# A recurrence, the routing behind it, sixteen experts and the final sum in one block

**Profile.** How to read it: one execution, slowest core, us unless ns; L and a number is a source line. 1 busy time by engine, 2 the same in 40 slices (tenths; PEclk the granted TensorE clock), 3 DMA queues, 4 the chain that set the end, 5 groups by cost and what they waited for, 6 DMA issues and landing times. The chain is left out here.

```text
span 1077.5 us, 15369 instructions
## 1 busy us (share of the span) xinstructions
PE 835.9 (78%) x4705; PEld 696.3 (65%) x4705; DVE 429.5 (40%) x1153; ACT 292.4 (27%) x797; POOL 336.0 (31%) x395
## 2 busy tenths in 40 slices
PE   6499899935989476665567592699999999999970
PEld 6356589822434266555556481699999999999960
DVE  0533234326554487888878227411111111111105
ACT  2011022200223344444443321033233233233210
POOL 1174012256664175444442000112222222222210
PEclk9999989965789767888868795599999999999995
DMA  8350079941110100000000010769989999999926
GB/s 274 112 200 34 0 255 348 351 134 39 40 39 1 41 1 1 1 1 0 0 0 0 1 60 24 269 236 340 339 346 338 340 346 339 339 355 336 342 86 234
DMA packets 75633, 176.18 MB, mean 164 GB/s; under 512 B 17758, under 2 KB 46768, under 8 KB 63568
## 3 DMA queue, kind: packets, MB, share of 16 engines
q1 hardware_dynamic: 65856, 149.95, 39.2%
q0 software_dynamic: 9744, 25.84, 6.8%
HBM read 150.98 MB, written 24.77 MB: 163 GB/s over the span
## 5 line engine op out<-in xcount | busy, mean ns | idle before, releaser
L547 PEld LDWEIGHTS b_hp<-b_xT,b_wa 128*128 128x128 f32 x1504 | 177.4, 194 | 4.1 <-issue 1.8
L587 ACT ACTIVATE b_hT<-b_hp,b_ba 128x128 f32<-128x128 f32 x376 | 102.1, 382 | 283.6 <-PE b_hp L547 283.6
L547 PE MATMUL b_hp<-b_xT,b_wa 128*128 128x128 f32 x1504 | 177.9, 277 | 1.2 <-DVE b_xT L599 1.2
L556 PE MATMUL b_yp<-b_wb,b_hT 128*128 128x256 f32 x752 | 169.9, 379 | 0.0
L556 PEld LDWEIGHTS b_yp<-b_wb,b_hT 128*128 128x128 f32 x752 | 139.3, 190 | 17.0
L649 POOL DMA_INDIRECT picked<-b_yo,b_dest x47 | 46.7, 994 | 246.0 <-DVE b_token L618 226.3
L1103 PE MATMUL pa<-rp,kq 128*128 128x128 f32 x384 | 66.6, 335 | 59.6 <-ACT rp L1203 46.3
L1103 PEld LDWEIGHTS pa<-rp,kq 128*128 128x128 f32 x384 | 60.1, 240 | 64.3 <-issue 50.4
L655 POOL DMA_INDIRECT b_xr<-tokens,b_token x47 | 45.3, 963 | 126.2 <-DVE b_token L618 112.1
L599 DVE COPY b_xT<-b_tp 128x256 f32<-128x256 f32 x47 | 19.9, 424 | 158.7 <-PE b_tp L536 158.7
L608 DVE TENSOR_TENSOR b_yo<-b_yp,b_bb 128x256 f32<-128x256 f32 x47 | 19.9, 424 | 146.8 <-PE b_yp L556 146.8
(11 more groups left out here) (273 smaller groups left out, 1281.0 us busy)
## 6 DMA issues: line engine op xcount, KB each, us to landing
b_wa<-in_W SPq DMA_DIRECT2D x47, 1024.0 KB
b_wb<-in_W SPq DMA_DIRECT2D x47, 1024.0 KB
a_wa<-in_W1e SPq DMA_DIRECT2D x39, 256.0 KB, 3.6
a_wb<-in_W2e SPq DMA_DIRECT2D x39, 256.0 KB, 4.7
b_bb<-in_b SPq DMA_DIRECT2D x47, 128.0 KB
rows<-zero SPq DMA_DIRECT2D x1, 4992.0 KB, 22.0
a_xr<-rows SPq DMA_DIRECT2D x39, 128.0 KB, 4.3
outs<-a_yo POOLq DMA_DIRECT2D x39, 128.0 KB, 4.1
```

The costliest lines, as they stand in the source:

```text
L547: last = nc.tensor.matmul(hp[b % 2][:, c // 4, c % 4, :], wa[b][:, k, c * P:(c + 1) * P], xT[b][:, k, :], start=(k == 0), stop=(k == KC - 1))
L556: last = nc.tensor.matmul(yp[b % 2][:, 0:D], hT[b][:, c, :], wb[b][:, c, :], start=(c == 0), stop=(c == C - 1))
L587: last = nc.scalar.activation(hT[b][:, c, :], hp[b % 2][:, c // 4, c % 4, :], ACT.Relu, bias=ba[b][:, c:c + 1])
```

**Timings so far.**

| quantity | before |
|---|---|
| median of 3 runs | 1083.38 us (1082.44 to 1085.0) |
| the profiled execution's own time | 1079.57 us |
| its span | 1077.5 us |
| PE busy | 835.9 us (78%) |
| DVE busy | 429.5 us (40%) |
| ACT busy | 292.4 us (27%) |
| POOL busy | 336.0 us (31%) |
| DMA moved | 176.18 MB, mean 164 GB/s |

**Reference program.**

```python
# x (2, 1024, 256); three stages, each on all tokens
q = cond_ref(x, cond)            # shared MLP + 8 experts (256 -> 256 -> 256), two chosen for each token
# attn_ref: token shift and projections give r, k, v, w (4 heads of 64), then over time
def step(S, inputs):
    rt, kt, vt, wt = inputs
    kv = kt[..., :, None] * vt[..., None, :]
    y = jnp.einsum('bhi,bhij->bhj', rt, S + u[None, :, :, None] * kv)
    S = wt[..., :, None] * S + kv
    return (S, y)
# y normalised in each head, then
x = x + yn @ W_o
# cond2_ref
u = gelu(cond @ W_proj + b_proj)
h = (u @ W_u)[:, None, :] + x @ W_e
# ffn_ref: 16 experts, two chosen for each token
logits = h @ Wr + br
probs = softmax(logits); topv, topi = top_k(probs, 2)
out = x + sum over the two chosen e of topv * (relu(h @ W1[e] + b1[e]) @ W2[e] + b2[e])   # hidden 1024
```

**Modification.** The hardware loop of the recurrence is written out. Each chunk's r, k, v and w are read in place. The rows of the conditioning vector are computed ahead of the first step, together with the product of the second half of the weight matrix and the router's weights. So a tile's h and its logits come from one turned tile of x. From the fourth tile on, each step carries those of three tiles earlier. The routing is cut into batches of 12, 2 and 2 tiles behind the last step. The clearing of semaphores moves to the end of GpSimd's stream of the stage before. Recurrence, routing, experts and combination become one block. The combination's reads are issued by two engines. The softmax's exponentials run ahead of the experts on ScalarE, and its sums just ahead of the combination.

```diff
-def recurrence(nc, d, t):
+def recurrence(nc, d, t, ctx):
...
-            step(0, 0, True, False)
-            with eng.Fori(0, (NJ - 2) // 2) as i:
-                step(2 * i + 1, 1, False, False)
-                step(2 * i + 2, 0, False, False)
-            step(NJ - 1, (NJ - 1) % 2, False, True)
+        for j in range(NJ):
+            step(j, j % 2, j == 0, j == NJ - 1)
...
+        def turn_x(n):
+            pe.wait_ge(o_taken, n + 1)
+            pe.wait_ge(kt_ready, min(n + 3, NT))
+            if n:
+                pe.wait_ge(xT_ready, n)
+            for k in range(KC):
+                last = nc.tensor.transpose(px[:, k * P:(k + 1) * P], t["x_tok"][:, tile_of(n), k * P:(k + 1) * P], t["ident"][:])
+            last.then_inc(x_turned, 1)
+
+        def hidden(n):
+            pe.wait_ge(xT_ready, n + 1)
+            if n:
+                pe.wait_ge(h_ready, n)
+            for k in range(KC):
+                nc.tensor.matmul(ph, xT[:, k, :], wmx[:, KC + k, 0:D], start=(k == 0), stop=(k == KC - 1))
+            for k in range(KC):
+                last = nc.tensor.matmul(plog, xT[:, k, :], wmx[:, KC + k, D:XD], start=(k == 0), stop=(k == KC - 1))
+            last.then_inc(h_done, 1)
...
             for b in range(B):
+                n = 2 * j + b
+                if n >= 3:
+                    turn_x(n - 3)
                 if not first:
-                    project(2 * j + b - 2, b)
+                    project(n - 2, b)
                 turn_keys(j, par, b)
...
+        def tokens(n):
+            dve.wait_ge(h_done, n + 1)
+            if n >= HL:
+                dve.wait_ge(h_stored[n % HL], 32 * (n // HL))
+            nc.vector.tensor_tensor(logits[:, n, :], plog, u_row[:, n % B, D:XD], ALU.add)
+            nc.vector.tensor_tensor(hl[n % HL][:], ph, u_row[:, n % B, 0:D], ALU.add).then_inc(h_ready, 1)
...
+        moments(NT - 1, NJ - 1, 1, 1)
+        residual_and_offsets(NT - 1, NJ - 1, 1, first=False)
+        choose_experts(0)
+        tokens(NT - 3)
+        choose_experts(1)
+        residual(NT - 1, NJ - 1, 1)
+        places(0)
+        tokens(NT - 2)
+        row_marks(0)
+        tokens(NT - 1)
+        choose_experts(2)
+        places(1)
+        row_marks(1)
+        places(2)
+        slots_of_experts()
+        row_marks(2)
+        slots_of_tokens()
+        lists()
+        softmax_input()
...
+            with nc.Block() as block:
+                @block.sync
+                def _(sp):
+                    wkv_sync(sp)
+                    sp.wait_ge(t["owner_ready"], 1)
+                    for b in range(RING2 - 1):
+                        load_weights(nc, sp, t, bufs, "b_", b, b, d["W1"], d["b1"], d["W2"], d["b2"])
+                    b_sync(sp)
+                    sum_sync(sp)
...
+                @block.vector
+                def _(dve):
+                    wkv_vector(dve)
+                    b_vector(dve)
+                    sum_vector(dve)
```

More of the change, by code:

```diff
@@ L394, in _ @@
                 link(nc.vector.tensor_copy(t[tag + "row"][:, k, :], picked[:]))
[L395 to L425, removed]
@@ L440, in slot_buffers @@
         "loaded": [ctx.enter_context(nc.semaphore(f"{tag}loaded{b}")) for b in range(RING)],
+        "stored": [ctx.enter_context(nc.semaphore(f"{tag}stored{b}")) for b in range(RING)],
     }
@@ new lines, in each_slot, with on_sync, fetch_rows, load @@
+    def each_slot(eng, slot, rounds=1):
+        with eng.Fori(0, whole // rounds) as i:
+            for r in range(rounds):
+                for j in range(RING):
+                    slot(i * (rounds * RING) + r * RING + j, j, i * rounds + r)
+        for s in range(whole // rounds * rounds * RING, slots):
+            slot(s, s % RING, s // RING)
+    def on_sync(sp):
+        def fetch_rows(s, b):
+            if not gathered:
+                sp.dma_start(xr[b][:], rows[bass.ds(s, 1), :, :].rearrange("s p c -> (s p) c")).then_inc(rows_in[b], 16)
+        def load(s, b, use):
+            sp.wait_ge(freed[b], 1 + use)
+            fetch_rows(s, b)
+            load_weights(nc, sp, t, bufs, tag, s, b, W1, b1, W2, b2)
+        for b in range(RING):
+            fetch_rows(b, b)
+        sp.wait_ge(rows_in[0], 16)
+        load_weights(nc, sp, t, bufs, tag, RING - 1, RING - 1, W1, b1, W2, b2)
+        with sp.Fori(1, whole) as i:
+            for j in range(RING):
+                load(i * RING + j, j, i)
+        for j in range(rest):
+            load(whole * RING + j, j, whole)
@@ new lines, in on_scalar, with hidden_values @@
+    def on_scalar(act):
+        def hidden_values(s, b, use):
+            act.wait_ge(h_ready, s + 1)
+            act.wait_ge(freed[b], 1 + use)
+            if b1 is None:
+                last = nc.scalar.activation(hT[b][:], hp[b % 2][:, 0, 0:C, :], ACT.Gelu)
+            else:
+                for c in range(C):
+                    last = nc.scalar.activation(hT[b][:, c, :], hp[b % 2][:, c // 4, c % 4, :], ACT.Relu,
+                                                bias=ba[b][:, c:c + 1])
+            last.then_inc(hT_ready, 1)
+        each_slot(act, hidden_values, 12 // RING)
@@ new lines, in on_gpsimd, with store, put_rows, gather @@
+    def on_gpsimd(pool):
+        def store(s, b, use):
+            pool.wait_ge(freed[b], 1 + use + 1)
+            pool.dma_start(outs[bass.ds(s, 1), :, :].rearrange("s p c -> (s p) c"), yo[b][:]).then_inc(stored[b], 16)
+        def put_rows(s, b, use):
+            pool.wait_ge(freed[b], 1 + use + 1)
+            pool.wait_ge(dest_ready, s + 1)
+            pool.sem_inc(sum_seen, 1)
+            pool.indirect_dma_start(outs, bass.IndirectOffsetOnAxis(dest[b][:, 0:1], 0), yo[b][:],
+                                    None).then_inc(stored[b], 16)
+        def gather(s, b):
+            pool.wait_ge(token_ready, s + 1)
+            pool.sem_inc(token_seen, 1)
+            pool.indirect_dma_start(xr[b][:], None, d["tokens2"],
+                                    bass.IndirectOffsetOnAxis(token[b][:, 0:1], 0)).then_inc(rows_in[b], 16)
+        if gathered:
+            for s in range(RING):
+                gather(s, s)
+            ahead = slots - RING
+            with pool.Fori(0, ahead // RING) as i:
+                for j in range(RING):
+                    put_rows(i * RING + j, j, i)
+                    gather(i * RING + j + RING, j)
+            for s in range(ahead // RING * RING, slots):
+                put_rows(s, s % RING, s // RING)
+                if s + RING < slots:
+                    gather(s + RING, s % RING)
+        else:
+            each_slot(pool, store)
+        for b in range(RING):
+            pool.wait_ge(stored[b], 16 * (whole + (b < rest)))
@@ L930, in _ @@
                     gather(i + 2)
+            for used in t["used"]:
+                pool.sem_clear(used)
         @block.vector
@@ new lines, in sb, with two, ps, sem @@
+    def sb(name, shape, dt=F32):
+        return ctx.enter_context(nc.sbuf_tensor("wkv_" + name, shape, dt))
+    def two(name, shape):
+        return [sb(f"{name}_{i}", shape) for i in range(2)]
+    def ps(name, shape, dt=F32):
+        return ctx.enter_context(nc.psum_tensor("wkv_" + name, shape, dt))
+    def sem(name):
+        return ctx.enter_context(nc.semaphore("wkv_" + name))
+    wo = sb("wo", [P, KC, D])
+    bonus_sel = sb("bonus_sel", [P, KC, HEADS])
+    pick = t["pick"]
+    def columns_of(all_chunks):
+        return [all_chunks[:, j].rearrange("p k b x -> p (k b x)") for j in range(NJ)]
@@ new lines, in recurrence @@
+    tot = [None] + [two(f"tot{l}", [P, COLS >> l]) for l in range(1, LEVELS)] + [[sb("tot_new", [P, COLS // CH])] * 2]
+    decay = two("decay", [P, COLS // CH])
+    A = two("A", [P, HEADS, CH])
+    kt = sb("kt", [P, KC, P])
+    state = sb("state", [P, B, KC, 2 * HD])
+    y0, y1, yn = two("y0", [P, D]), two("y1", [P, D]), two("yn", [P, D])
+    stats, aggr = sb("stats", [P, HEADS, 6]), two("aggr", [P, HEADS, 2])
+    dev, inv, off = two("dev", [P, HEADS]), two("inv", [P, HEADS]), two("off", [P, HEADS])
@@ new lines, in recurrence, with spare @@
+    cw, own = t["cw"], t["own"]
+    wmx, hl, logits = sb("wmx", [P, 2 * KC, XD]), [sb(f"hl{i}", [P, D]) for i in range(HL)], own["logits"]
+    u_col, u_rep, u_row, xT = sb("u_col", [P, KC, B]), sb("u_rep", [P, KC, B, P]), sb("u_row", [P, B, XD]), sb("xTt", [P, KC, P])
+    top, second = own["top"], own["second"]
+    def spare(l, first, tiles):
+        return rp[l][0][:].rearrange("p q h n -> p (q h n)")[:, first * E2:(first + tiles) * E2].rearrange(
+            "p (n e) -> p n e", e=E2)
+    oh, prod = (spare(l, 0, 2 * NT).rearrange("p (k n) e -> p k n e", k=2) for l in (0, 1))
@@ new lines, in outputs @@
+        def outputs(j, par, b):
+            n = 2 * j + b
+            if b == 0:
+                pe.wait_ge(right_ready, j + 1)
+            pe.wait_ge(picked, n * PAIRS + PAIRS)
+            if not (isinstance(n, int) and n == 0):
+                pe.wait_ge(y_taken, n)
```

(156 more changed lines are left out.)

1413 lines of the change are left out of this document (623 added, 790 removed).

**Forecast.** The prediction took the recurrence as bound by DVE (49.45 of 60 us busy), with a serial path behind it. It summed 1083 - 50 - 7 + 8 - 5 + 5 = 1034, shaded to 1032 us, 1014 to 1048 in 8 of 10 cases.

**Effect.** Faster: a run takes 1.6% less time than it did.

The changed kernel takes 1067.52 us (median of 4 runs, 1063.83 to 1069.43) beside 1084.19 us before (4 runs). The ratio is 0.9842, with an interval of 0.981 to 0.9874. That is 16.7 us less, where 51 were forecast.

The account below looks back on a forecast made before the run.

Parts of the forecast that it names:

- On DVE, 13 tiles at 0.17 + 0.42 in the recurrence (8 us): In the recurrence: operations added on DVE for 13 tiles, at 0.17 + 0.42 us each, cost 8 us.
- The way to slower: In the recurrence: PE's hidden product and turn ahead of each tile's outputs add 72 us, ending near 1098; slower given 0.03.
- Unrolling and the dropped copies of r, k and v give back some 5: In the recurrence: writing out the loop and dropping the copies of r, k and v save some 5 us.
- The owner list about 30 us after the last moments: In the routing behind the recurrence: the chain takes about 30 us, so the owner list comes near 631, 40 earlier.
- Table, lists and first gather in 15 to 18 us: Between owner list and experts: row marks, slot marks, table, lists and first gather take some 15 to 18 us without a barrier.
- Experts start about 50 us earlier: At the experts' start, read as near 698 us before: the shorter path ahead of it brings it about 50 us earlier.
- The experts' own rate: In the experts' stretch: their rate, with PE at full clock, stays untouched by the change.
- No block end and two queues at the end, to take off 7: At the combination: reads started 10.7 us after the last store's issue; no block end and two issuing queues save 7.
- The condition rows and a Gelu table, to cost 5: Ahead of the recurrence's first step: computing the condition rows and a Gelu table adds 5 us.

**Why the prediction was wrong.**

The time fell by 16.7 us where a fall of 51 was forecast, and it lies outside the range of 1014 to 1048 us. The direction was right. **The main cause is a wait that the change put into the recurrence.** For each tile DVE stops in front of the logits until PE has made a product that stands, in PE's stream, behind other work for the next tile. In the trace of the changed kernel that is 36.6 us of waiting in 13 waits, and the recurrence takes 240.7 us instead of 212.0, with DVE busy for as long as before (171.7 us after 172.7) and the granted clock the same (0.79 after 0.80). That gives back most of the 33 us that the routing gains behind it. With only the order of the work altered, so that the product runs where PE was idle and DVE asks for it later, the kernel took 1047.75 us (1046.37 when run again), at 0.966 and 0.968 of the kernel before, where the change itself stands at 0.984. The reordered recurrence took 224.1 us. That is 16.6 us less, and still 12 us more than before, as 11.3 us of the waiting was left and some had moved to other operations.

The traces fall some 39 us short of the sum that was forecast (9.7 us gained, against 49 before it was shaded to 1032). Of these, 26 lie in the recurrence (3 forecast, 28.7 measured), 7 in the chain up to the owner list, 8 between that list and the first expert, and 3 in the experts' own stretch; the start and the end came out 4 us better.

Step by step:

- **"On DVE, 13 tiles at 0.17 + 0.42 in the recurrence (8 us)": the step that failed.** The operations cost that (0.17 and 0.41 us each). The sum priced only what was added to the busy time of the engine that bounds the stretch, and took PE's idle share as room. PE had that room, but not at that place of its stream. With the condition work taken out of the steps, the recurrence took 198.2 us instead of 240.7: it cost 42.5 us there, of which 36.6 are DVE's waits ahead of the logits, 4.7 more busy time of DVE and 1.2 other idle time.
- **The way to slower, "cross waits stretch each of 16 tiles by 4.5 us", was set aside because of PE's idle share.** It was the right mechanism at somewhat over half its size: 36.6 us in 13 waits is 2.8 us each. (Its end of 1098 is not 1034 + 72, which is 1106; it comes out only if the 8 us of operations are inside the 72.) The idle share was no evidence against it. In one tile PE waited 5.6 us for the last three levels of the next chunk's weights, while the product behind them was ready to run.
- **"Unrolling and the dropped copies of r, k and v give back some 5": under-sized.** Between the two profiles the recurrence without the condition work was 13.8 us shorter than before, 5.6 of it busy time of DVE (167.0 after 172.7) and 8.2 idle time. In the changed kernel DVE's first product of w took 0.48 us instead of 0.83, the running prefix 0.53 instead of 0.64 (48 times), and the idle time ahead of the choices fell from 25.0 to 17.7 us. The running prefix in the groups by line of the changed kernel, up to 620 us (busy us, mean ns, idle us ahead of it):

```profile
L1457 DVE TENSOR_TENSOR wkv_pre<-wkv_pre,wkv_tot 128x256 f32<-128x256 f32 x48 | 25.3, 528 | 5.0
```

  The trace speaks against the dropped loop register as what made them shorter. One and the same operation is short or long by what GpSimd does meanwhile. In the kernel before, whose loop takes its addresses from a register, the running prefix took 0.42 to 0.43 us in all 21 cases in which GpSimd had nothing under way, and 0.82 on average in the 27 in which it had. In the changed kernel it took 0.43 in 29 cases and 0.69 on average in 19. The first product of w ran beside GpSimd in 7 of 8 cases before and in 2 of 8 after. Why fewer of them meet, and what shortened the idle time, was not separated.
- **The owner list about 30 us after the last moments: 38.0.** The chain of short operations was counted about right. Unpriced were the row marks, 0.26 us each in a group of 24 (6.2 us) where 0.17 was taken, waits for the residual of the last tile and for the product of the 15th (1.4 and 1.75 us), and 2.6 us from the last moments to the first reduction. Against 71.0 us before, this part gained 33 us.
- **Table, lists and first gather in 15 to 18 us, where they took 27: 25.1.** The term that was mis-sized is the table, 32 products in pairs of instructions. It was in plain sight: the 13.08 us that PE was busy between 680 and 700 us before were read as the experts' start, but PE worked on the table until 690.6 us. The timeline of the kernel before, then of the changed kernel:

```profile
676.66 13.98 PE L330 MATMUL b_tk<-b_in_slot,b_in_row 128*128 128x47 f32 x64 [13.98 <-DVE b_in_row L410]
...
674.77 13.89 PE L1224 MATMUL wkv_pa<-k_all,acc 128*128 128x47 f32 x64 [11.21 <-DVE k_all L1610]
...
688.76 0.21 DVE L1618 TENSOR_SCALAR b_token<-wkv_pa 128x47 uint32<-128x47 f32 x1 [12.59 <-PE wkv_pa L1224]
```

  PE needs 13.89 us for the table, 0.22 us for each instruction at a granted clock of 0.50. It took 13.98 us before too, with DVE preparing the second half beside the first. So the table stayed. Of the 2.3 us gained, 1.4 lie between the owner list and the table's first product and 0.8 behind its last, where the barrier stood; what the barrier alone was worth was not separated.
- **"Experts start about 50 us earlier": 2.8 us in the traces.** The first expert product came at 695.49 us after 698.25. The gain of 35 us behind the recurrence was eaten by 28.7 in it and 3.8 ahead of it.
- **The experts' own rate "is untouched": held.** From first product to last store it was 349.3 us after 346.7, and 345.9 in the run that differs only in the queue of the combination's reads, so that spread is no effect of the change.
- **No block end and two queues at the end, to take off 7: 9.6.** The reads start 2.6 us after the last store instead of 10.7. With one queue instead of two the kernel took 1066.78 us, the same as with two, so the block end is the part that counts. The sums, interleaved in pairs, take 12.9 instead of 16 us.
- **The condition rows and a Gelu table, to cost 5 ahead of the first step: 3.8 in the trace,** of which 2.7 had arisen before the block of the recurrence began.

**What to carry to other kernels.**

An engine's idle share says how much work fits, and its order of instructions says where. Before work is moved into a loop, write down for each engine what stands ahead of it in the stream and what that waits for. If the consumer is the engine that bounds the loop, put the producer ahead of the part that waits for others and ask for its result as late as the buffers allow; here that was worth 20 us with no operation added or removed. A wait that is removed in one half of a loop may reappear in the other. With the order altered in the second tile of each chunk alone, the waits there fell from 4.0 to 4.7 us each to under 0.7, those in the first tiles doubled, and the kernel took 1059.71 us, 0.982 of the kernel before, where the change stood at 0.984. So read the length of the whole loop and not the wait.

**What the runs showed of the hardware.**

- PE's idle gaps cost a second time. After 5.6 us in which PE did nothing in one tile of the recurrence, the four instructions of the product for h took 1.91 us and those for the logits 0.87 us. In the next tile, where PE had been at work for 4 us, the same took 1.03 and 0.51 us. So some 1.2 us of the 4.69 that DVE waited for them is the lower clock of these eight instructions (an estimate from these rows). The windows view of the changed kernel over these two places and over a part of the table's products, with the granted clock in the third column from the right:

```profile
508.00:510.00 2.00, 2.00 (x8) 1.64 (x7) 0.00 (x0) 0.00 (x0) 1.37 (x3) 0.50 0.00 0
...
520.00:521.00 1.00, 1.00 (x7) 0.92 (x7) 0.21 (x2) 0.72 (x3) 0.82 (x2) 1.00 0.07 16
...
678.00:682.00 4.00, 4.00 (x20) 4.00 (x21) 0.00 (x0) 0.00 (x0) 0.00 (x0) 0.50 0.89 249
```

  These are the two levels of TensorE's clock, 1.2 and 2.4 GHz. The Trainium skill, TensorE: Matmul & The Clock Gate, "Part 1: The HAM clock gate", says that "the default state is throttled, and activity releases the throttle"; the first two rows agree, with 0.50 behind the idle gap and 1.00 behind steady work. The third row does not. PE's records of the table stand one behind the other from 674.77 to 688.66 us, and the granted clock was 0.50 to the end; here the measured clock decides. So a PE that is busy in the profile is not for that at the higher level; the granted clock of the stretch has to be read.
- Some operations of DVE take longer beside GpSimd. In the kernel before, the running prefix, a product of two tiles in SBUF, took 0.94 us beside an operation of GpSimd and 0.43 us when GpSimd had nothing under way. DVE's product of v with a tile in PSUM took 0.42 us all 16 times, 7 of them beside GpSimd. The timeline of the kernel before:

```profile
483.20 0.73 POOL L1299 TENSOR_TENSOR kq<-k,suf 128x256 f32<-128x256 f32 x1
483.27 0.94 DVE L1367 TENSOR_TENSOR pre<-pre,tot 128x256 f32<-128x256 f32 x1
...
494.82 0.43 DVE L1367 TENSOR_TENSOR pre<-pre,tot 128x256 f32<-128x256 f32 x1
```

- The kernel with all condition work behind the steps spread over 29 us in four runs, where the four of the changed kernel lie within 5.6. Its tail is a chain that hands each tile back and forth between PE, ScalarE and DVE. The mean granted clock of its four executions was 0.886, 0.878, 0.881 and 0.855, for 1052.84, 1064.02, 1068.33 and 1081.91 us; the changed kernel's four had 0.869 to 0.873. So the slowest had the lowest clock. In which stretch they differ stays open, as only one execution has a trace.
